# A vision transformer of two layers: the order of SyncE's transfers within an attention step

### Which function is being tuned?

```python
h = _L0_tok_ref(x, L0_tok_W, L0_tok_b)
h = jnp.concatenate([jnp.broadcast_to(cls_tok, (h.shape[0], 1, h.shape[2])), h], axis=1)
h = h + _L0_attn_ref(_layernorm(h, axis=-1), ...)   # with rotary embedding
h = h + _L0_ffn_ref(_layernorm(h, axis=-1), ...)    # 4 experts, the best of each token
h = h + _L1_attn_ref(_layernorm(h, axis=-1), ...)   # causal, without rotary embedding
h = h + _L1_ffn_ref(_layernorm(h, axis=-1), ...)

# either attention: 12 heads of 16, causal
q, k, v = (proj(wq), proj(wk), proj(wv))
score = jnp.einsum('bhqd,bhkd->bhqk', q, k) / jnp.float32(np.sqrt(dh))
score = score + jnp.where(causal, jnp.float32(NEG), jnp.float32(0.0))
attn = jax.nn.softmax(score, axis=-1)
out = jnp.einsum('bhqk,bhkd->bhqd', attn, v)
return out.transpose(0, 2, 1, 3).reshape(B, S, D) @ wo.T
```

### Which lines change?

Only SyncE's program in the attention phases changes. The four stores of tile rows go to the end of the step, ahead of the second store of y; the loads of the third and fourth tile and the first store of y go behind the last read of a part. The third part of q is written before the second is read, and the third part of k is written before its second part is read back.

```diff
                 next_tile(0)
                 residuals(v)
-                keep(tile_at(s, 0))
+                write(i, 0, HI)
                 next_tile(1)
-                write(i, 0, HI)
                 write(i, 0, MID)
                 stack(i, 0, HI)
                 write(i, 1, HI)
+                write(i, 0, LO)
                 stack(i, 0, MID)
-                keep(tile_at(s, 1))
-                write(i, 0, LO)
                 stack(i, 1, HI)
-                next_tile(2)
                 write(i, 1, MID)
                 stack(i, 0, LO)
+                write(i, 1, LO)
+                stack(i, 1, MID)
+                stack(i, 1, LO)
+                next_tile(2)
                 store(v, 0)
-                stack(i, 1, MID)
-                write(i, 1, LO)
                 next_tile(3)
-                keep(tile_at(s, 2))
-                stack(i, 1, LO)
+                for n in range(4):
+                    keep(tile_at(s, n))
                 store(v, 1)
-                keep(tile_at(s, 3))
```

### What did one profiled run look like?

The page is one execution under the profiler, slowest core; times in us unless marked ns, Lnnn a source line. Parts: engine busy times, 40 slices in busy tenths (PEclk is TensorE's granted clock), DMA queues, the critical chain, the costliest instruction groups (busy, mean ns, idle before and its releaser), DMA issues. The chain is left out here.

```text
span 3650.2 us, 73793 instructions
## 1 busy us (share of the span) xinstructions
PE 2989.8 (82%) x27030; PEld 2629.9 (72%) x27030; DVE 1954.2 (54%) x4983; ACT 1331.6 (36%) x2996; POOL 957.4 (26%) x1645
## 2 busy tenths in 40 slices
PE   4789888988888878499997377878787777869999
PEld 3677777777777767499997266666566666659999
DVE  3666666666666557533332455656565655444443
ACT  1333333434334421233332144444344444423333
POOL 3323323333233237400001332333232333100000
PEclk8899999999999965599999688989898888889999
DMA  4565665656656443211211455556565656411111
GB/s 114 129 138 128 139 143 122 146 134 137 148 124 139 95 147 109 84 57 57 60 53 54 96 112 119 120 121 123 113 126 111 131 114 126 85 55 53 45 52 39
DMA packets 323505, 383.31 MB, mean 105 GB/s; under 512 B 57346, under 2 KB 293282, under 8 KB 310914
## 3 DMA queue, kind: packets, MB, share of 16 engines
q1 hardware_dynamic: 308738, 358.08, 42.5%
q0 software_dynamic: 9472, 19.38, 1.9%
q10 hardware_dynamic: 4992, 1.82, 0.2%
HBM read 247.55 MB, written 129.76 MB: 103 GB/s over the span
## 5 line engine op out<-in xcount | busy, mean ns | idle before, releaser
L643 DVE TENSOR_REDUCE a_mx<-a_ps_b 128x2 f32<-128x394 f32 (+1 forms) x1024 | 573.3, 565 | 550.4 <-PE a_ps_b L729 541.0
L724 PE MATMUL a_ps_b<-a_KT,a_QT 96*128 96x197 bf16 (+1 forms) x3072 | 375.8, 233 | 348.6 <-DMA a_KT<-scratch 339.6
L453 ACT ACTIVATE a_probs<-a_ps_c 128x394 f32<-128x394 f32 (+1 forms) x1024 | 501.1, 504 | 434.3 <-PE a_ps_c L729 356.4
L724 PEld LDWEIGHTS a_ps_b<-a_KT,a_QT 96*128 96x128 bf16 (+1 forms) x3072 | 247.3, 110 | 401.2 <-DMA a_KT<-scratch 355.7
L769 PE MATMUL a_ps_work<-a_xs,a_wqk 128*96 128x394 f32 x1280 | 366.1, 427 | 46.9 <-DVE a_rest L625 27.8
L724 PE MATMUL a_ps_c<-a_QT,a_KT 99*128 99x197 bf16 (+1 forms) x3072 | 375.1, 233 | 3.3 <-DMA a_QT<-a_mT 1.9
L769 PEld LDWEIGHTS a_ps_work<-a_xs,a_wqk 128*96 128x96 f32 x1280 | 239.3, 203 | 114.7 <-DVE a_rest L625 55.1
L729 PE MATMUL a_ps_b<-a_mask_q,a_ident_b 128*128 128x256 bf16 (+1 forms) x1024 | 315.3, 308 | 0.0
L729 PE MATMUL a_ps_c<-a_mask_k,a_ident_b 128*128 128x256 bf16 (+1 forms) x1024 | 309.7, 302 | 0.0
L724 PEld LDWEIGHTS a_ps_c<-a_QT,a_KT 99*128 99x128 bf16 (+1 forms) x3072 | 211.8, 109 | 100.3 <-issue 59.9
L395 POOL TENSOR_TENSOR a_parts<-a_rest,a_parts 96x788 bf16<-96x788 f32 x128 | 204.8, 1600 | 186.3 <-ACT a_parts L477 186.1
(11 more groups left out here) (182 smaller groups left out, 5722.8 us busy)
## 6 DMA issues: line engine op xcount, KB each, us to landing
scratch<-a_parts SPq DMA_DIRECT2D x384, 147.8 KB, 4.1
a_QT<-scratch SPq DMA_DIRECT2D x384, 147.8 KB, 4.7
a_KT<-scratch SPq DMA_DIRECT2D x384, 147.8 KB, 3.7
a_patches<-in_patches SPq DMA_DIRECT2D x99, 480.0 KB, 4.2
h_attn<-a_y SPq DMA_DIRECT2D x128, 96.0 KB
e_x<-sorted_x SPq DMA_DIRECT2D x37, 288.0 KB, 2.8
sorted_y<-e_y SPq DMA_DIRECT2D x37, 288.0 KB, 2.2
f_h<-h_attn SPq DMA_DIRECT2D x33, 288.0 KB, 3.0
```

Source lines behind the costliest of these rows:

```text
L453: nc.scalar.activation(dst[:, heads[0]:heads[0] + n], ps_c[k % 2][0:size, 0:n * width].rearrange("p (h q) -> p h q", h=n), ACT.Exp, scale= ...
L643: nc.vector.tensor_reduce(mx[0:size, g, t, heads[0]:heads[0] + n], ps_b[k % 2][0:size, 0:n * width].rearrange("p (h q) -> p h q", h=n), AX ...
L724: mm(bank[0:l1 - l0, n * width:(n + 1) * width], left[0:depth, hd, at + l0:at + l1], right[0:depth, hd, at + r0:at + r1], start=(n == 0), ...
```

### How fast was the old version?

| what | value |
|---|---|
| time, median of 3 | 3655.77 us (3652.24 to 3657.53) |
| the profiled execution: time, span | 3652.06 us, 3650.2 us |
| mean granted TensorE clock | 0.891 of full speed |
| busy: TensorE matmul, VectorE, ScalarE, GpSimd | 82%, 54%, 36%, 26% of the span |
| write of a part (`scratch<-a_parts`): count, issue to landing | 384, 4.1 us |
| read of a part into KT, into QT: count each, issue to landing | 384, 3.7 us and 4.7 us |

### Did it help?

Change in run time: -5.8%.

The changed kernel takes 3446.94 us (3443.00 to 3450.89, median of 4 runs) against 3656.65 us for the kernel before (median of 4): a ratio of 0.9423, with a 95% interval of 0.9412 to 0.9435, or 209.7 us less. The profiled execution has a span of 3446.5 us, 203.7 us less than before.

What follows compares the result with a forecast made beforehand. TensorE was taken as nearly always busy in both attention phases, its one large wait being for k's last piece. Removable 31 x 7.0 + 31 x 3.3 = 319 us, less a tenth 285 us, gave 3370 us, range 3300 to 3450.

Steps and rivals of the forecast that it cites:

- the step that it followed: Second attention phase: k's third part, ready about 2583.1, written 2594.1, read back 2597.7; new order reads about 7 us earlier.
- this return of the clock: Both attention phases: removing TensorE's idle time should spare some matmuls the slower rate right after the wait; no size given.
- its deduction: Both attention phases: a tenth off 319 us, leaving 285 us, as the projection-to-next-step chain stays nearly as long as TensorE's work.
- The feared loss: Attention phases: bunched stores free row buffers late; VectorE's additions and projections wait some 6 us in 64 steps; about 3700 us; slower 0.03.

### Why the prediction came out as it did

**The main cause was named rightly.** The prediction said that the third part of k was ready early and written late, because SyncE's program put the write behind the reads of the second part, and that TensorE waited for it at the start of every step. The new order of writes and reads alone, with the stores and loads left between them, took the kernel to 3509.28 us, 0.9578 of before, or 73% of the gain of the full change (0.9423, 3446.94 us). TensorE's wait for k fell from 339.6 to 212.2 us by the order alone, and to 162.5 us with the full change. Two writes of k now land side by side instead of one behind the other.

**The stores were blamed for too much, the loads were left out.** The prediction said that k's third part was read back behind a store that waits for a tile's rows. It read that wrongly: in the step that it followed transfer by transfer, this store goes out at 2594.49, 0.04 us behind the write in front of it, and takes 0.45 us. Of the 526.3 us that SyncE spends at such stores, 517 stand at the first one of a step, ahead of the step's first write, and 0.3 at those between the first write and the last read. With that store moved away SyncE waits for q's next part instead: in the changed kernel its wait for one of ScalarE's casts into the parts is 298.6 us, and was 97.6. With the new order and the stores left in place SyncE still spent 544.0 us at them and the kernel was 4.2% faster; with only the stores of rows moved it gained 0.3%. What the prediction did not count is the load of the next tile, 480 KB in the first phase, issued just ahead of the write of k's second part: moving the loads of the third and fourth tile alone gave 1.4% (3590.84 us beside 3639.36), and in the first phase that write then landed in a median of 4.9 us instead of 5.8.

**The first phase was under-sized.** It was to give 3.3 us a step, 102 us, less a tenth; it gave 120.7. Its count of 3.5 us by which the last read there would go out sooner, for which the prediction shows no row, measured 4.3: counted from the end of q's second write, the last read of k was issued by 19.2 us in the median step before and by 14.9 after. The wait went from 112.5 to 23.6 us. TensorE's busy time in the phase fell by 43.9 us (1070.74 to 1026.89) with the same work, at a granted clock of 0.97 instead of 0.93, and a wait for VectorE's tile a_rq took 11.8 us back. The prediction named this return of the clock and then let it vanish in its deduction. It came in the first phase only: in the second, busy time rose by 7.5 us (922.92 to 930.46).

**The second phase was the step that failed.** It was to lose its whole wait of 7.0 us a step, 217 us, because the last read would go out about 7 us sooner; it gave 83.2 us, and 138.9 us of its wait of 227.0 remain. Counted again from the end of the second write of q, the step that the prediction followed had the last read issued by 20.2 us, and was to have it by 13.0. Over the 32 steps of the phase the median went from 18.9 to 15.3 us, so the gain was 3.6 us and not 7. That step was thus one of the slower ones, and the times put into the new order were too short. In the mean step of the changed kernel the reads of k's first part start 0.3 us later than was reckoned; the two rows of three reads take SyncE 1.68 us each, where 1.23 and 1.2 were reckoned; and the write of k's second part takes 5.2 us to land instead of about 4.5. That landing was mis-sized and did not grow: it took a median of 5.4 us before the change and 5.0 after, and 5.7 us in the very step that it followed, from this write to the reads behind it at 2592.87:

```profile
2587.19 0.38 SPq L299 DMA_DIRECT2D scratch<-a_parts  x1
```

The issue times did grow: the three reads of k's first part took 1.34 us in the mean step before. Much of the chain that is left is shared DMA time. With about 42% of the bytes read back left out, and the same transfers in the same order, the kernel took 3309.14 us, TensorE's wait fell to 63.2 us, and the second phase was 127.9 us shorter than in the changed kernel, about what the prediction had too much. The reads of k's first part then started 4.1 us after q's second write instead of 6.5. But this link was as long before the change (6.4 us), so the closer order did not make it so.

SyncE's order still takes its part. With k's second and third part written ahead of the reads of k's first, the second phase lost another 77.2 us. But the first phase grew by 51.8 us: ScalarE's small read of the maxima landed late (in the whole span a wait of 56.4 us that was 2.3), and TensorE's busy time rose by 25.4 us. The kernel gained only 0.4 points of its ratio, 3432.49 us.

The Trainium skill, "Trainium Kernel Development and Optimization", section "Key Constraints", says that transfers issued from SyncE, ScalarE and GpSimd run on the same 16 DMA engines and interleave. This case's runs agree: only the order of SyncE's transfers was changed, and a read of 13.9 KB from ScalarE's own queue landed later, so that TensorE's wait for it grew from 2.3 to 56.4 us.

**The feared loss did not come.** No new wait for the row buffers appeared: behind the change TensorE's wait for normalized rows is 61.1 us, and was 61.5. (That case was also added up wrongly: 6 us in each of 64 steps is 384 us, about 100 us more than the forecast gain, which gives some 3750 us and not 3700.) The time of 3446.94 us was in the range (3300 to 3450), but at its very end, and one of the four runs, 3450.89 us, lies outside; the forecast of 3370 was 77 us too low, and the second phase is where it was lost. That it still lay inside is partly luck, as the first phase gave more than its forecast while the second gave far less.

### What carries over to other kernels?

When one queue carries write-then-read trips through HBM, try to issue a write whose data is ready ahead of a read that waits for an earlier landing: the landings then overlap, which was worth 4.2% here. It can go too far: with two more writes moved ahead, the second phase gained 77.2 us and the first lost 51.8, where a small transfer of another queue landed later. Look at whether an engine's wait at an instruction delays anything before blaming it: of 526.3 us of waiting at stores, 0.3 stood between a step's first write and its last read, while loads of 480 KB in the wrong place, at which SyncE hardly waited, cost most of 1.4%. And when you reckon a new order transfer by transfer, take each landing time from the very transfer that it stands for, over many steps: the median of all writes was 4.1 us, but the write that this chain hangs on took 5.4.

### What did the runs show of the hardware?

- A write of a part, 147.8 KB, landed in a median of 4.1 us before, 4.6 us in the changed kernel, and 2.9 us with about 42% of the bytes read back left out.
- SyncE's issue of the three reads of k's first part took more than 2 us in 3 of the 32 steps of the second phase before (median 1.23 us, longest 2.63) and in 11 of 32 in the changed kernel (median 1.31, longest 2.59).
- The first row-score matmuls after an idle stretch of 4.87 us took 0.51 us for two; after one of 1.64 us, in the run with fewer bytes, they took 0.34 us. The mean granted clock of the whole span went from 0.891 before to 0.909 with the change, and to 0.929 with the bytes of q left out.
